# Two of a step's four window copies made on ScalarE in a graph attention kernel

### What is the reference?

```python
h = relu(layernorm(x))
# a layer
fs = (h @ Ws + bs).reshape(-1, H, D)
fd = (h @ Wd + bd).reshape(-1, H, D)
e = leaky_relu(fs[src] + fd[dst], 0.2)
logits = einsum('ehd,hd->eh', e, attn)
m = segment_max(logits, dst)
ex = exp(logits - m[dst])
alpha = ex / segment_sum(ex, dst)[dst]
out = elu(segment_sum(alpha[:, :, None] * fs[src], dst))
# layer 0 -> layernorm(out + h) -> layer 1 -> layernorm(out); result: x + that
```

### What does the change do?

Lanes 2 and 3 of a step's windows are copied by ScalarE, with two register loads of its own. It copies those of the next step between the fifth and the sixth rectification of a step, and those of a layer's first step after the destination rows are in. A new semaphore, `copied`, counts them, and TensorE waits for it beside `prep_ready`. In ScalarE's program the last four steps of a layer's loop are written out, since the last has no next step.

```diff
+        copied = sem("copied")
...
+        def windows_of(s, lanes, engine):
+            why = "the tiles' windows are made on the chip within these bounds"
+            _, at = nc.values_load_multi_w_load_instructions(
+                wlist[0:1, ds(s * LANES + lanes[0], len(lanes))], engines=(engine,),
+                min_val=0, max_val=NW - 1, skip_runtime_bounds_check_because=why)
+            return [nc.s_assert_within(w, 0, NW - 1, skip_runtime_bounds_check_because="as above") for w in at]
...
+            def window_copies(k, s, u):
+                at = windows_of(s, (2, 3), mybir.EngineType.Activation)
+                least(act, zT_mm, (k - 1) * KC)
+                for j in range(2):
+                    last = nc.scalar.activation(fdw[0:FDP, u % 2, 2 + j, :],
+                                                fd3[0:FDP, ds(at[j], 1), :].rearrange("p a n -> p (a n)"), ACT.Copy)
+                last.then_inc(copied, 1)
...
                 rectify(k, 4)
+                if ahead:
+                    window_copies(k + 1, s + 1, u + 1)
                 rectify(k, 5)
...
+                act.wait_ge(fd_stored, fd_final(l))
+                window_copies(l * S, 0, 0)
                 for u in range(RING):
-                    edges(l, l * S + u, u, u == 0)
-                with act.Fori(1, LOOPS) as i:
+                    edges(l, u, u, u == 0)
+                with act.Fori(1, LOOPS - 1) as i:
                     for u in range(RING):
-                        edges(l, l * S + i * RING + u, u)
+                        edges(l, i * RING + u, u)
+                for u in range(RING):
+                    edges(l, S - RING + u, u, False, u < RING - 1)
...
-                at = windows_of(s)
+                at = windows_of(s, (0, 1), mybir.EngineType.DVE)
                 least(ve, zT_mm, (k - 1) * KC)
-                for j in range(LANES):
-                    w = nc.s_assert_within(at[j], 0, NW - 1, skip_runtime_bounds_check_because="as above")
-                    copy(fdw[0:FDP, b, j, :], fd3[0:FDP, ds(w, 1), :].rearrange("p a n -> p (a n)"))
+                for j in range(2):
+                    copy(fdw[0:FDP, b, j, :], fd3[0:FDP, ds(at[j], 1), :].rearrange("p a n -> p (a n)"))
...
                 te.wait_ge(prep_ready, k + 1)
+                te.wait_ge(copied, k + 1)
```

More of the change, by code:

```diff
@@ L634, in correction, with edges @@
                 nc.scalar.activation(c1[:, 0:H], d1[:, 0:H], ACT.Exp).then_inc(c1_ready, 1)
-            def edges(l, k, u, first=False):
+            def window_copies(k, s, u):
[5 more added lines that the diff above has]
+                last.then_inc(copied, 1)
+            def edges(l, s, u, first=False, ahead=True):
+                k = l * S + s
                 prev, b = k - 1, (u - 1) % 2
```

### Where does the old version spend its time?

One profiled execution on the slowest core, in us unless ns is written; L12 is line 12 of the kernel. 1 busy time (PEld: TensorE's weight loads), 2 busy tenths in 40 slices (PEclk: granted clock), 3 DMA queues, 4 the chain that ended last, 5 costly groups with the idle time before them and its releaser, 6 DMA issues.

```text
span 1307.0 us, 38742 instructions
## 1 busy us (share of the span) xinstructions
PE 988.0 (76%) x15340; PEld 699.7 (54%) x15340; DVE 810.0 (62%) x2159; ACT 454.8 (35%) x953; POOL 393.1 (30%) x425
## 2 busy tenths in 40 slices
PE   3799059999999999995287919999999999998000
PEld 2555047777777777773154516666666666665000
DVE  5476237777777777774688634555555555555484
ACT  2000024444444444442544004444444444444131
POOL 1100404344343343421310042443434434330330
PEclk9699579999999999997597959999999999999555
DMA  6316737767667677653421274677676766762640
GB/s 225 136 46 123 275 137 219 228 200 227 217 206 227 207 225 221 199 195 143 151 80 43 62 247 130 203 228 216 207 234 202 223 221 201 232 207 98 217 136 23
DMA packets 76357, 235.90 MB, mean 180 GB/s; under 512 B 19306, under 2 KB 32095, under 8 KB 76052
## 3 DMA queue, kind: packets, MB, share of 16 engines
q0 software_dynamic: 31520, 156.30, 40.2%
q1 hardware_dynamic: 44788, 78.98, 17.2%
HBM read 185.83 MB, written 43.44 MB: 175 GB/s over the span
## 4 chain that ended last, share of the span: by engine, by line
PE 61%; ACT 12%; DVE 9%; DMA 5%; issue 3%; SPq 3%; POOL 0%; ACTq 0%; DVEq 0%; POOLq 0%
PE ps L1251 20%; PE ps L1261 12%; PE ps L1252 8%; ACT work L619 7%; PE ps L1175 7%; PE ps L1298 5%; PE ps L1303 4%; DMA gring<-in_x_dram 2%; PE ps L1277 2%; ACT prob L623 2%; DMA work<-dloc_rows 2%; ACT work L686 2%; PE ps L1268 2%; SPq L428 1%; SPq L382 1%
## 5 line engine op out<-in xcount | busy, mean ns | idle before, releaser
L566 POOL DMA_INDIRECT gring<-fs_table,srcq x352 | 339.4, 964 | 686.2 <-PE ps L1298 227.9
L619 ACT ACTIVATE work<-ps 128x512 f32<-128x512 f32 x528 | 315.9, 598 | 574.5 <-PE ps L1252 574.2
L1251 PE MATMUL ps<-ident,gring 128*128 128x128 f32 x2112 | 434.0, 287 | 80.0 <-DVE work L953 75.0
L1251 PEld LDWEIGHTS ps<-ident,gring 128*128 128x128 f32 x2112 | 302.6, 143 | 173.2 <-issue 144.9
L1252 PE MATMUL ps<-work 96*128 96x128 bf16 x2112 | 391.4, 222 | 0.0
L1261 PE MATMUL ps<-work,attn 128*32 128x128 f32 x4224 | 223.6, 284 | 29.4 <-ACT work L619 29.4
L1252 PEld LDWEIGHTS ps<-work 96*128 96x128 bf16 x2112 | 235.3, 111 | 0.0
L1175 PE MATMUL ps<-wts,gring 128*128 128x384 f32 x480 | 171.4, 521 | 5.8 <-ACT gring L606 2.9
L950 DVE COPY work<-fd 96x776 bf16 x352 | 115.3, 386 | 85.0 <-PE ps L1252 58.6
L1261 PEld LDWEIGHTS ps<-work,attn 128*32 128x32 f32 x4224 | 86.4, 109 | 109.7 <-issue 56.2
L1175 PEld LDWEIGHTS ps<-wts,gring 128*128 128x128 f32 x480 | 97.4, 205 | 75.5 <-issue 20.5
(11 more groups left out here) (202 smaller groups left out, 927.9 us busy)
## 6 DMA issues: line engine op xcount, KB each, us to landing
states<-acc SPq DMA_DIRECT2D x88, 392.0 KB, 4.7
work<-dloc_rows SPq DMA_DIRECT2D x88, 96.0 KB, 5.1
fd<-pieces SPq DMA_DIRECT2D x120, 48.5 KB, 1.9
gring<-fs_table,srcq POOLq DMA_INDIRECT x352
fs_table<-tbls SPq DMA_DIRECT2D x10, 388.0 KB, 2.6
wts<-in_L_gnn_W1s_dram SPq DMA_DIRECT2D x1, 2304.0 KB, 10.0
wts<-in_L_gnn_W1d_dram SPq DMA_DIRECT2D x1, 2304.0 KB, 18.0
wts<-in_L_gnn_Wos_dram SPq DMA_DIRECT2D x1, 2304.0 KB, 21.2
```

Of the source, the lines that this page charges most:

```text
L566: po.indirect_dma_start(gring[:, u, j, :], None, fs_table[l], bass.IndirectOffsetOnAxis(ap=srcq[:, s * LANES + j:s * LANES + j + 1], axis=0))\
L619: nc.scalar.activation(rz[:, c % ZB, :], ps[:, 2 + c % ZB, :], ACT.Relu).then_inc(relu_done, 1)
L1251: turn(out_of(j), gring[:, u, j, cols], ident[:, :])
```

### How long did it take before?

| what | before |
|---|---|
| median of 3 executions (lowest to highest) | 1310.81 us (1309.43 to 1311.14) |
| profiled execution: its own time, span | 1308.78 us, 1307.0 us |
| TensorE busy, weight loads | 988.0 us, 699.7 us |
| VectorE busy | 810.0 us |
| ScalarE busy | 454.8 us |
| GpSimd busy | 393.1 us |
| chain that ended last | PE 61%, ACT 12%, DVE 9%, DMA 5% |
| mean granted TensorE clock | 0.898 |

### Faster or slower?

New time over old: 1.0027, so close to no change.

| what | before | after |
|---|---|---|
| median (lowest to highest), 15 runs each | 1309.59 us (1307.78 to 1313.81) | 1313.92 us (1310.19 to 1316.06) |
| ratio, 95% interval | | 1.0027 (1.0016 to 1.0038) |
| profiled execution: span | 1307.0 us | 1312.5 us |
| VectorE busy | 810.0 us | 754.9 us |
| ScalarE busy | 454.8 us | 593.6 us |

The kernel became slower by 0.27%, about 3.5 us (2.1 to 5.0), by the ratio of the executions; the two medians lie 4.3 us apart. The two profiled executions differ by more, 5.5 us, since 1.56 us of it arises before 84 us, ahead of any instruction that the change touched; what follows compares stretches, not spans.

A forecast was written before the change was run, and what follows sets the result against it. Each of a layer's 44 steps was taken as bounded by a loop through TensorE. VectorE's relief brings nothing and late ScalarE copies add 0 to 17 us, likeliest 2 us, giving 1313 us, between 1307 and 1326.

The forecast's parts named there:

- copies that come too late in the steady steps: ScalarE's copies delay the sixth rectification by 0 to 0.2 us a step; 0 to 17 us over 86 steps, likeliest 2.
- The relief of VectorE comes out of slack and brings nothing: VectorE, each step: two copies fewer, 0.7 us, and half the register loads save no time, since VectorE waits for TensorE.
- ScalarE's two copies take 1.5 to 1.6 us and fit between the fifth and the sixth rectification if the register loads run under the fifth: ScalarE, between fifth and sixth rectification: the copies fit the free 1.89 us, with 0.2 us to spare.
- The case in which the loads follow it: ScalarE's register loads come after the fifth rectification: 1.9 to 2.1 us against 1.89, sixth rectification 0 to 0.2 us late.
- Its estimate of the loads: ScalarE's two register loads take 0.25 to 0.4 us, from half of the 0.51 us VectorE idles before its four copies.
- TensorE's additional wait falls ahead of a stretch in which it waits for the exponential anyway: TensorE, each step: the added wait comes before an existing wait for ScalarE's exponential; no time was put down for it.
- At a layer's start the change gives or takes under 1 us: Start of a layer: VectorE and ScalarE copy side by side, which changes the time by under 1 us either way.
- The rival of a gain: Shorter VectorE chain releases correction and merge earlier, saving 0.05 us a step, 1306.5 us; faster by over 0.2% had chance 0.13.

### Why was the prediction right or wrong?

The kernel became slower by 0.27%, 3.5 us (2.1 to 5.0), mainly from two causes of about equal size. TensorE's additional wait costs 0.10 us in each step that begins at the head of its loop, 20 of 88: with that wait alone added to the kernel before, and nothing copied elsewhere, such steps of layer 0 went from 9.95 to 10.06 us and the kernel took 1.0016 times as long (1.0006 to 1.0025). ScalarE rectifies six chunks in a step, and its copies, made between the fifth and the sixth, put off the sixth rectification of each layer's first step by 0.9 us, 1.85 us in all: with them moved to the layer's start, 2.11 us from the fifth to the sixth became 1.19 again, and the change's ratio of 1.0027 became 1.0014. With the wait taken out of the later steps besides, the kernel took 0.9992 times as long as before (0.9982 to 1.0001), though ScalarE still copied two of the four windows of each step.

- *The forecast*: 1313 us, in a range of 1307 to 1326; 1313.92 us were measured. It gave 0.40 to slower by over 0.2%, and a little more, 0.47, to a difference within 0.2%. That the time came out so close was luck. The forecast added 2 us to a base of 1310.81 us, the median of three executions, which lies 1.2 us above that of fifteen. All of the 2 us stood for copies that come too late in the steady steps, and there they cost nothing. The 3.5 us that came arose mainly in two other places, for which the forecast had put nothing, or an amount under 1 us either way.
- *"The relief of VectorE comes out of slack and brings nothing"*: right. With only the relief made (two windows left uncopied), the ratio was 0.9997 (0.9986 to 1.0008), and the time reappeared in VectorE's waits, most of it in the one for TensorE's sums of weights, 0.46 us before and 0.99 us then. (The 2.4 us that VectorE's weighting was said to start ahead of TensorE's need are counted from its end, 1016.49; from its start, 1016.22, to 1018.93 are 2.7 us. The slack is there either way.)
- *"ScalarE's two copies take 1.5 to 1.6 us and fit between the fifth and the sixth rectification if the register loads run under the fifth"*: right for the steady steps. The pair took 1.59 us, began 0.12 us after the fifth rectification and left 0.17 us to spare. The case in which the loads follow it and cost up to 0.2 us a step didn't come about; the 2 us that the forecast put down for it were not there. Its estimate of the loads, 0.25 to 0.4 us, was half or more of the 0.51 us that VectorE idles before its copies with four loads; but with two loads VectorE idled 0.71 us there, so that idle time was no measure of a load.
- *"TensorE's additional wait falls ahead of a stretch in which it waits for the exponential anyway"*, so that it costs nothing: this is the step that failed. TensorE does wait for the exponential, 0.34 us at a loop's head, but there the exponential itself stands behind the first rectification in ScalarE's order, and that one waits for TensorE's first chunk. A later start of TensorE thus puts off the very thing that it then waits for. Its queue's gap went from 0.25 to 0.36 us in layer 0 and from 0.27 to 0.40 us in one such step of layer 1, and its wait for the exponential stayed at 0.34 us. In the other steps there is no gap in TensorE's work at that place in either kernel.
- *"At a layer's start the change gives or takes under 1 us"*: the start itself, where both engines copy side by side, is harmless: copies placed there ended 24 us before the first rectification. The mis-sized term is that of the first steps. The forecast read the free 1.89 us in a steady step and used it for all; in a layer's first step, without the sums of the step before, 0.60 us are free, and 1.59 us of copies don't fit. That is 0.9 us a layer.
- *The rival of a gain*, an earlier correction and merge, brought nothing: with the relief alone the steady steps of layer 0 kept their 9.55 us.

The sum from the traces, with a layer's steps counted from 0: the loop-head steps after the first of each layer add 1.6 us, the first steps 1.85 us. Step 4 of layer 0, the first in the loop, is longer by 0.95 us; the remaining steps give back 0.6 us. Together 3.8 us, against 3.5 measured. Of what is given back, 0.3 us is step 6 of layer 0 (9.86 us in the profile of before alone, 9.56 in the others), so steps 4 to 6 together are longer by 0.7 us, and 0.4 us are the last three steps of both layers, which the change writes out in ScalarE's program behind the loop (in layer 0 9.48 us instead of 9.55).

What makes step 4 of layer 0 long stays open. Part of it is a pause of TensorE in the middle of the dots, the products that form the logits, released by nothing that the profile shows:

```profile
229.10 0.38 PE L1276 MATMUL ps<-work,attn 128*32 128x128 f32 x2 [0.51 <-issue]
```

The 0.95 us appeared in the two profiles that have the wait on the copies in each step (9.70 us before; 10.65 us in the change and 10.53 us with the second step's copies made at the layer's start, with pauses of 0.51 and 0.33 us) and not with only a second wait on the semaphore already reached (9.90), nor with the change kept but without that wait in the later steps and without the copies in the first step (9.69). The traces hold a hint: the queue that brings in instructions moves one 16 KB packet ahead of this place in every kernel. It starts 1.7 us before these dots in both kernels that pause, and 2.1 to 3.2 us before them in the four that don't. Which engine the packet is for isn't shown, and no run moved it. The Trainium skill (Runtime: NRT & Kernel Launch, Instruction fetch mechanics) says that a taken branch outside the present window of instructions has to fetch first; the pause lies amid straight code, and no run here shows whether such a fetch has a part in it.

### What carries over to other kernels?

Copies that go to an idle engine are free where their gap holds them, and the gap must be read in each kind of step: a first step that lacks the work of the one before it has a shorter one. A wait that is long satisfied can still cost time, here 0.1 us a loop head, where the engine's own queue is what the rest waits for. A wait that another wait already implies can be left out: here TensorE waits for the sixth rectification, which ScalarE makes after the copies. Before moving work off an engine, look at what ends its next idle time: here VectorE waited 1.10 us for TensorE in each step, so its relief could bring nothing.

### What did the runs show of the hardware?

One more wait on TensorE, on a semaphore already reached, lengthened the gap at the end of a loop of four steps from 0.25 to 0.36 us in layer 0 and from 0.27 to 0.40 us at one loop end of layer 1, and a step of layer 0 there by 0.10 us. In the steps inside the loop, where matmuls were running at the time, neither a gap nor a longer step showed. For comparison, the Trainium skill (Advanced Engine Details and Errata, Control Flow Timing) gives about 51 ns for a branch and 108 ns for a compare-and-branch; the gap of 0.27 us, with two waits already in it, is longer than both together, and no run here takes it apart.

Two register loads on ScalarE, with the wait behind them, let its next copy start 0.12 us after the end of the rectification ahead of them in the loop's steps, and 0.01 to 0.03 us after it in the first four and last four steps of a layer, which lie outside ScalarE's loop. An instruction without loads ahead of it, the exponential, starts about 0.1 us before that end. The 0.51 us that VectorE idled before its copies can't be set beside this as the price of four loads, for with two it idled 0.71 us.

Both layers' loops ran at a granted clock of 1.00, the higher of the two levels, 2.4 GHz, before and after.
